# GELU and SwiGLU expert layers: softmax exponential by tanh behind the first activations, two norms in one pass, a constant matrix built at another place

**Profiler page.** One profiled execution on the slowest core, in us unless ns is written; L12 is line 12 of the kernel. 1 busy time (PEld: TensorE's weight loads), 2 busy tenths in 40 slices (PEclk: granted clock), 3 DMA queues, 4 the chain that ended last, 5 costly groups with the idle time before them and its releaser, 6 DMA issues. The chain is left out here.

```text
span 906.2 us, 13800 instructions; the slowest of 8 cores (890.3 to 906.2 us)
## 1 busy us (share of the span) xinstructions
PE 797.6 (88%) x4595; PEld 571.3 (63%) x4595; DVE 559.8 (62%) x1425; ACT 436.9 (48%) x1022; POOL 242.2 (27%) x290
## 2 busy tenths in 40 slices
PE   4879999877999999979979998798789978987978
PEld 2436665556883466658856764598557747854757
DVE  4557667744447766554476873723768857755954
ACT  2458777417730366547476633201467503216942
POOL 1000000003317444533279620220496400000000
PEclk9657669797999999989999999658899998987999
DMA  5468999313450000021061203000403021110001
GB/s 141 159 212 239 322 309 320 113 30 114 139 167 35 0 2 2 2 70 47 1 184 47 76 1 111 1 1 1 113 18 88 17 71 37 53 29 0 3 1 35
DMA packets 32104, 75.05 MB, mean 83 GB/s; under 512 B 5009, under 2 KB 16289, under 8 KB 29730
## 3 DMA queue, kind: packets, MB, share of 16 engines
q1 hardware_dynamic: 32034, 74.16, 26.6%
HBM read 53.05 MB, written 21.10 MB: 82 GB/s over the span
## 5 line engine op out<-in xcount | busy, mean ns | idle before, releaser
L77 PE MATMUL bank<-parts 128*128 128x512 f32 (+1 forms) x346 | 143.2, 414 | 21.2 <-ACT arena L621 8.8
L81 PE MATMUL bank<-parts 128*128 128x512 f32 (+1 forms) x346 | 135.0, 390 | 0.2
L78 PE MATMUL bank<-parts 128*128 128x512 f32 (+1 forms) x346 | 134.6, 389 | 0.0
L1294 ACT ACTIVATE arena<-arena,small 128x512 f32<-128x512 f32 (+3 forms) x160 | 104.5, 654 | 62.0 <-DVE small L1281 61.4
L219 POOL TENSOR_TENSOR rstd<-var,mhalf 128x4 f32<-128x4 f32 (+1 forms) x15 | 14.5, 968 | 392.6 <-DVE var L205 392.6
L1281 DVE CUSTOM_DVE_ANT_0 arena<-bank,arena 128x512 f32<-128x512 f32 (+3 forms) x128 | 74.6, 584 | 51.9 <-PE bank L1268 41.0
L1326 PE MATMUL bank<-mats,arena 128*128 128x128 f32 x544 | 96.7, 313 | 2.1 <-ACT arena L1294 1.2
L77 PEld LDWEIGHTS bank<-parts 128*128 128x128 f32 x346 | 67.5, 195 | 46.9 <-issue 15.4
L1326 PEld LDWEIGHTS bank<-mats,arena 128*128 128x128 f32 x544 | 65.5, 155 | 39.2 <-issue 26.9
L1340 DVE COPY arena<-bank 128x512 f32<-128x512 f32 (+2 forms) x112 | 70.3, 629 | 10.4 <-PE bank L1326 10.2
L81 PEld LDWEIGHTS bank<-parts 128*128 128x128 f32 x346 | 67.1, 194 | 15.3 <-DVE parts L488 1.0
(11 more groups left out here) (316 smaller groups left out, 1506.3 us busy)
## 6 DMA issues: line engine op xcount, KB each, us to landing
shift<-arena SPq DMA_DIRECT2D x16, 1280.0 KB, 9.7
arena<-shift SPq DMA_DIRECT2D x16, 1024.0 KB, 10.1
arena<-in_l_w SPq DMA_DIRECT2D x68, 192.0 KB, 3.9
arena<-in_l_w SPq DMA_DIRECT2D x16, 514.0 KB, 5.1
arena<-in_l_w SPq DMA_DIRECT2D x9, 384.0 KB, 3.6
arena<-in_l_qk SPq DMA_DIRECT2D x8, 258.0 KB, 2.7
stacks<-in_stacks SPq DMA_DIRECT2D x1, 1280.0 KB
arena<-in_l_w SPq DMA_DIRECT2D x9, 128.0 KB, 2.4
```

The source lines that it names most:

```text
L77: pe.matmul(out, wh, xh, start=start, stop=False)
L78: pe.matmul(out, wl, xh, start=False, stop=False)
L81: return pe.matmul(out, wh, xl, start=False, stop=stop)
L1294: eng.activation(sc, sc, ACT.Exp, scale=-1.0, bias=self.at(self.stats, i), accum_out=self.sum_of(i)).then_inc(s.exp, 1)
```

**Old kernel.**

- median of 2 runs: 909.55 us (907.15 to 911.95)
- time of the profiled execution: 908.12 us
- its span, slowest core: 906.2 us (the cores: 890.3 to 906.2)
- PE busy: 797.6 us, 88%
- DVE busy: 559.8 us, 62%
- ACT busy: 436.9 us, 48%
- POOL busy: 242.2 us, 27%
- granted clock of TensorE, by core: 0.900 to 0.922

**Task.**

```python
def _L1_ffn_ref(x, w1, b1, w2, b2, w3, b3, gate_w, gate_b):      # 8 experts, hidden 256, top 2
    gate_weights = jax.nn.softmax(x @ gate_w + gate_b, axis=-1)
    topk_vals, topk_idx = jax.lax.top_k(gate_weights, TOP_K)
    h = jax.nn.gelu(jnp.einsum('bse,neh->bsnh', x, w1) + b1, approximate=False)
    h = jax.nn.gelu(jnp.einsum('bsnh,nhk->bsnk', h, w2) + b2, approximate=False)
    expert_out = jnp.einsum('bsnh,nhe->bsne', h, w3) + b3
    gathered = jnp.take_along_axis(expert_out, topk_idx[..., None], axis=2)
    return jnp.sum(topk_vals[..., None] * gathered, axis=2)

def _L3_ffn_ref(x, ln_scale, ln_bias, gate_w, Wg, Wu, Wd, sWg, sWu, sWd):
    ...
    xn = (xf - mu) * jax.lax.rsqrt(var + LN_EPS) * ln_scale + ln_bias
    probs = jax.nn.softmax(xn @ gate_w.T, axis=-1)
    tk_probs, tk_idx = jax.lax.top_k(probs, TOP_K)
    tk_probs = tk_probs / (jnp.sum(tk_probs, axis=-1, keepdims=True) + EPS)
    ...
    out = _swiglu(xf, sWg, sWu, sWd)          # silu(x @ wg) * (x @ wu) @ wd
    for e in range(NUM_EXPERTS):
        out = out + w[:, e:e + 1] * _swiglu(xf, Wg[e], Wu[e], Wd[e])

x = x + 0.5 * _L0_ffn_ref(_layernorm(x), ...);  x = x + _L0_attn_ref(_layernorm(x), ...);  x = x + 0.5 * _L0_ffn_ref(...)
x = x + 0.5 * _L1_ffn_ref(_layernorm(x), ...);  x = x + _L1_attn_ref(_layernorm(x), ...);  x = x + 0.5 * _L1_ffn_ref(...)
x = x + 0.5 * _L2_ffn_ref(_layernorm(x), ...);  x = x + _L2_attn_ref(_layernorm(x), ...);  x = x + 0.5 * _L2_ffn_ref(...)
x = x + 0.5 * _L3_ffn_ref(_layernorm(x), ...);  x = x + _L3_attn_ref(_layernorm(x), ...);  x = x + 0.5 * _L3_ffn_ref(...)
```

**Modification.**

`take_table` runs one element-wide activation at the head of a call. The softmax's exponential is computed as tanh(z/2), and `softmax_out` turns it into exp(z) = (1 + t) / (1 - t) with three VectorE operations. In the GELU call that activation follows the first expert's GELUs. In SwiGLU, `NormPair` takes the statistics once, computes both powers in one GpSimd operation and scales twice; the second set of transposes goes between the gate and up products of the first expert, and the first expert's hidden product moves behind the logits on VectorE. `Selector` moves behind the second GELU call, and `OwnFirst` writes its result in place.

```diff
--- before.py
+++ after.py
@@ -108,9 +108,10 @@
         self.w2 = sb("w2", [P, 1024])
         self.stats = sb("stats", [P, TB, 6])
         self.mv = sb("mv", [P, TB, 2])
-        self.var = sb("var", [P, TB])
-        self.rstd = sb("rstd", [P, TB])
-        self.mhalf = sb("mhalf", [P, TB])
+        self.var = sb("var", [P, 2 * TB])
+        self.rstd = sb("rstd", [P, 2 * TB])
+        self.mhalf = sb("mhalf", [P, 2 * TB])
+        self.warm = sb("warm", [P, 1])
         self.small = sb("small", [P, 64])
         self.gates = [sb(f"gate{i}", [P, 64]) for i in range(4)]
         self.arena = sb("arena", [P, ARENA])
@@ -160,6 +161,10 @@
         for _ in range(n):
             pe.matmul(bank[:, :], self.idle[:, 0:P], self.idle[:, :], start=True, stop=True)
 
+    def take_table(self, act, function):
+
+        act.activation(self.warm[:, :], self.mhalf[:, 0:1], function)
+
     def mat(self, name):
         return self.mats[:, MATS.index(name), :]
 
@@ -217,6 +222,50 @@
         m, nt = self.m, self.tiles
         eng.wait_ge(m.ln_var, self.n + 1)
         eng.tensor_tensor(m.rstd[:, 0:nt], m.var[:, 0:nt], m.mhalf[:, 0:nt], ALU.pow).then_inc(m.ln_rstd, 1)
+
+
+class NormPair:
+
+
+    def __init__(self, m, src, dst, dst2, tiles):
+        self.m, self.src, self.dst, self.dst2, self.tiles = m, src, dst, dst2, tiles
+        self.n, self.first = m.n_ln, m.n_norm
+        halves = tiles // HALF
+        self.other = namedtuple("Other", "first tiles dst")(self.first + halves, tiles, dst2)
+        m.n_ln += 1
+        m.n_norm += 2 * halves
+
+    def dve_first(self, eng, ch):
+        m, nt = self.m, self.tiles
+        for t in range(nt):
+            last = eng.bn_stats(m.stats[:, t, :], self.src[:, t, :])
+        ch.link(last)
+        for t in range(nt):
+            last = eng.bn_aggr(m.mv[:, t, :], m.stats[:, t, :])
+        ch.link(last)
+        eng.tensor_scalar(m.var[:, nt:2 * nt], m.mv[:, 0:nt, 1], 1 + LN_EPS, LN_EPS * LN_EPS, ALU.mult, ALU.add)
+        eng.tensor_scalar(m.var[:, 0:nt], m.mv[:, 0:nt, 1], 1.0, LN_EPS, ALU.mult, ALU.add).then_inc(m.ln_var, 1)
+
+        eng.wait_ge(m.ln_rstd, self.n + 1)
+        self.scale(eng, self.dst, 0)
+        eng.wait_ge(m.ln_norm, self.first + nt // HALF)
+
+    def dve_other(self, eng):
+        self.scale(eng, self.dst2, self.tiles)
+        eng.wait_ge(self.m.ln_norm, self.first + 2 * (self.tiles // HALF))
+
+    def scale(self, eng, dst, at):
+        m = self.m
+        for t in range(self.tiles):
+            last = eng.tensor_scalar(dst[:, t, :], self.src[:, t, :], m.mv[:, t, 0:1], m.rstd[:, at + t:at + t + 1],
+                                     ALU.subtract, ALU.mult)
+            if t % HALF == HALF - 1:
+                last.then_inc(m.ln_norm, 1)
+
+    def pool(self, eng):
+        m, n = self.m, 2 * self.tiles
+        eng.wait_ge(m.ln_var, self.n + 1)
+        eng.tensor_tensor(m.rstd[:, 0:n], m.var[:, 0:n], m.mhalf[:, 0:n], ALU.pow).then_inc(m.ln_rstd, 1)
 
 
 class Turn:
@@ -388,9 +437,14 @@
 
 
 def softmax_out(eng, ch, m, nt):
+
     sm, rc = m.small[:, 16:16 + nt], m.small[:, 32:32 + nt]
     e3 = m.gates[1][:, 0:nt * NE].rearrange("p (t e) -> p t e", e=NE)
     p3 = m.gates[2][:, 0:nt * NE].rearrange("p (t e) -> p t e", e=NE)
+    tanh, upper = m.gates[1][:, 0:nt * NE], m.gates[2][:, 0:nt * NE]
+    ch.link(eng.tensor_scalar(upper, tanh, -1.0, 1.0, ALU.mult, ALU.add))
+    ch.link(eng.reciprocal(upper, upper))
+    ch.link(eng.scalar_tensor_tensor(out=tanh, in0=tanh, scalar=1.0, in1=upper, op0=ALU.add, op1=ALU.mult))
     ch.link(eng.tensor_reduce(sm, e3, AX.X, ALU.add))
     ch.link(eng.reciprocal(rc, sm))
     ch.link(eng.tensor_tensor(p3, e3, rc.unsqueeze(2).to_broadcast([P, nt, NE]), ALU.mult))
@@ -599,6 +653,7 @@
 
     def act(self, eng):
         m, s = self.m, self.s
+        m.take_table(eng, ACT.Gelu)
         order = self.order()[:self.FIRST]
         early = self.FIRST if self.call else 1
         for e, i in order[:early]:
@@ -606,8 +661,6 @@
         self.turn.act(eng)
         for e, i in order[early:]:
             self.high(eng, e, i)
-        eng.wait_ge(s.exp_in, 1)
-        eng.activation(m.gates[1][:, 0:TB * NE], m.gates[0][:, 0:TB * NE], ACT.Exp).then_inc(s.exp, 1)
 
         def gelus(e, which):
             ready, done, h, at = [(s.h1_ready, s.gelu1, self.h1, 0), (s.h2_ready, s.gelu2, self.h2, 2)][which]
@@ -627,6 +680,8 @@
                     eng.activation(self.h1h[:, slot, :], h[:, slot, :], ACT.Copy).then_inc(s.h1_high, 1)
 
         gelus(0, 0)
+        eng.wait_ge(s.exp_in, 1)
+        eng.activation(m.gates[1][:, 0:TB * NE], m.gates[0][:, 0:TB * NE], ACT.Tanh, scale=0.5).then_inc(s.exp, 1)
         self.high(eng, 2, 0)
         gelus(1, 0)
         for e in range(NE):
@@ -653,10 +708,9 @@
             (TB * NE * NE,), (S,))
         self.wh, self.wl, xh, xl = m.carve((NE + 1, 2 * HID), (NE + 1, 2 * HID), (S,), (S,), of=m.parts)
         self.xh, self.xl = xh[:, 0:self.n], xl[:, 0:self.n]
-        self.norm = Norm(m, m.x, m.xn, tiles)
+        self.norm = NormPair(m, m.x, m.xn, m.xn2, tiles)
         self.turn = Turn(m, self.norm, [(m.xt[:, :], None, None), (xh, None, None)])
-        self.norm2 = Norm(m, m.x, m.xn2, tiles, twice=True)
-        self.turn2 = Turn(m, self.norm2, [(self.xa, "l3_s", "l3_b")])
+        self.turn2 = Turn(m, self.norm.other, [(self.xa, "l3_s", "l3_b")])
 
     def sync(self, eng):
         m, s = self.m, self.s
@@ -683,7 +737,6 @@
 
     def pool(self, eng):
         self.norm.pool(eng)
-        self.norm2.pool(eng)
 
     def split_weights(self, eng, e):
 
@@ -698,11 +751,11 @@
 
     def dve(self, eng, ch):
         m, s, nt = self.m, self.s, self.tiles
-        self.norm.dve(eng, ch)
+        self.norm.dve_first(eng, ch)
         self.split_weights(eng, 0)
         self.turn.wait(eng)
         eng.tensor_tensor(self.xl, m.xt[:, 0:self.n], self.xh.bitcast(F32), ALU.subtract).then_inc(s.x_split, 1)
-        self.norm2.dve(eng, ch)
+        self.norm.dve_other(eng)
         self.split_weights(eng, 1)
 
         def hidden(e):
@@ -713,8 +766,6 @@
                 eng.wait_ge(s.silu, 2 * e + j + 1)
                 eng.tensor_tensor(self.h[:, e % 2 * 2 + j, 0:self.n], self.sg[:, j, 0:self.n],
                                   m.bank[2 + j][:, 0:self.n], ALU.mult).then_inc(s.h_ready, 1)
-
-        hidden(0)
 
         eng.wait_ge(s.const, 32)
         eng.wait_ge(s.logits, 1)
@@ -722,6 +773,7 @@
         z3 = z.rearrange("p (t e) -> p t e", e=NE)
         ch.link(eng.tensor_copy(z, m.bank[4][:, 0:nt * NE]))
         softmax_in(eng, ch, m, z3, nt, s.exp_in)
+        hidden(0)
         eng.wait_ge(s.exp, 1)
         p3 = softmax_out(eng, ch, m, nt)
         rank = m.gates[3][:, 0:nt * NE].rearrange("p (t e) -> p t e", e=NE)
@@ -760,6 +812,8 @@
 
             after(eng, s.h_ready, 2 * e)
             for half, bank in ((0, 0), (1, 2)):
+                if e == 0 and half == 1:
+                    self.turn2.pe(eng)
                 for j in range(2):
                     at = half * HID + j * P
                     last = product(eng, m.bank[bank + j][:, 0:self.n],
@@ -785,7 +839,6 @@
         self.turn.pe(eng, 20 if self.call else ENTERING)
         self.turn.wait(eng)
         up(0)
-        self.turn2.pe(eng)
         eng.wait_ge(s.const, 32)
         self.turn2.wait(eng)
         for t in range(nt):
@@ -806,12 +859,13 @@
                 after(eng, s.h_ready, 2 * (e - 1) + j + 1)
                 eng.activation(self.sg[:, j, 0:self.n], m.bank[j][:, 0:self.n], ACT.Silu).then_inc(s.silu, 1)
 
+        m.take_table(eng, ACT.Silu)
         self.turn.act(eng)
+        self.turn2.act(eng)
         silus(0)
-        self.turn2.act(eng)
         eng.wait_ge(s.exp_in, 1)
         z = slice(0, self.tiles * NE)
-        eng.activation(m.gates[1][:, z], m.gates[0][:, z], ACT.Exp).then_inc(s.exp, 1)
+        eng.activation(m.gates[1][:, z], m.gates[0][:, z], ACT.Tanh, scale=0.5).then_inc(s.exp, 1)
         for e in range(1, NE + 1):
             silus(e)
 
@@ -2410,9 +2464,8 @@
         first, second = m.own[:, 0:1], m.own[:, 1:2]
         eng.tensor_scalar(front, a, first, None, ALU.mult)
         ch.link(eng.tensor_scalar(back, a, second, None, ALU.mult))
-        eng.scalar_tensor_tensor(out=front, in0=b, scalar=second, in1=front, op0=ALU.mult, op1=ALU.add)
-        ch.link(eng.scalar_tensor_tensor(out=back, in0=b, scalar=first, in1=back, op0=ALU.mult, op1=ALU.add))
-        ch.link(eng.tensor_copy(m.x[:, :, :], m.xn[:, :, :]))
+        ch.link(eng.scalar_tensor_tensor(out=a, in0=b, scalar=second, in1=front, op0=ALU.mult, op1=ALU.add))
+        ch.link(eng.scalar_tensor_tensor(out=b, in0=b, scalar=first, in1=back, op0=ALU.mult, op1=ALU.add))
 
     def none(self, eng):
         pass
@@ -2422,7 +2475,7 @@
 
 LAYERS = [
     lambda m: [MixFfn(m, 0), RelativeAttention(m), MixFfn(m, 1)],
-    lambda m: [GeluMoe(m, 0), RotaryAttention(m), Selector(m), GeluMoe(m, 1)],
```

(1 more changed line is left out.)

**Effect.** The edit saved 0.64% of the run time.

The changed kernel took 905.96 us (median of 43 runs) against 911.69 us (42 runs of the kernel before, taken beside them). The ratio is 0.9936, with a 95% interval of 0.9915 to 0.9957: 5.8 us less, between 3.9 and 7.7. The ratio leaves out slow executions, in most of which one half of the chip showed a lower granted clock, while the medians are over all. The profiled execution has a span of 901.6 us on its slowest core (885.2 to 901.6 over the cores); PE is busy for 797.4 us, DVE 562.4, ACT 433.2, POOL 241.8, hardly changed.

The account below looks back on a forecast made before the run. The heads of the four touched calls were taken as bound by chains between engines, with TensorE waiting. 8.2 + 1.0 - 1.0 + 0.3 = 8.5 us less, from 909.55 to 901.0 us, 8 times in 10 between 895.5 and 906.0.

Parts of the forecast that it names:

- the waits at the heads of the two GELU calls: GELU heads: 3.5 of TensorE's 4.39 us wait go in each call, 1.2 more at the second's norm power; together 8.2.
- a better clock: GELU calls: with shorter waits the matmuls after them may run at full clock instead of half, about half a microsecond each.
- a loss of 1.0 in the first SwiGLU call: First SwiGLU call: hidden product and three small operations join the first down product's chain, logits come earlier; about 1 us lost.
- 0.3 gained in the second: Second SwiGLU call, of half width: the same changes gain about 0.3 us.
- table load and order: GELU gate: table taken earlier and exponential behind the first GELUs together save 3.5 of 4.39 us in each call.
- The selection matrix: Second GELU call: its 7.04 us on GpSimd delay the norm's power, VectorE waits 2.23 us; moving it saves 1.2.
- the other side's case: Gate's longer VectorE chain delays the second expert's hidden split, denser matmuls get less clock; GELU gain given back, 912 us.
- the forecast's own terms: First SwiGLU call: hidden product 1.28 us and three small operations 0.8 lost, logits about 0.7 us earlier.

**Why the prediction was right, and which terms were off.**

The prediction said 8.5 us less, as a sum of 8.2 us from the waits at the heads of the two GELU calls, 1.0 from a better clock there, a loss of 1.0 in the first SwiGLU call and 0.3 gained in the second. Measured were 5.8 us less (3.9 to 7.7; ratio 0.9936), and 7.9 when the four calls are read by themselves in one profile of each kernel. That 7.9 lies so near 8.5 is in part luck: the GELU calls brought 1.7 us less than forecast and the second SwiGLU call 1.1 more.

**The main cause is the order in the GELU gate.** Before, the first expert's products lay ready while ScalarE waited for the gate's logits, took the exponential and loaded a table, and TensorE stood 4.39 us for its banks. With only the plain exponential moved behind the first expert's GELUs (and the GELU table taken at entry) the two GELU calls came down by 2.9 and 3.2 us; the changed kernel as a whole brought 3.3 and 4.2.

**Tanh was not what paid.** The prediction counted table load and order together. In the second call tanh left at the old place, ahead of the GELUs, gained 1.1 us; tanh behind the GELUs gained 2.4; the exponential there, with two more table loads, 3.2. In the first call the three gained 2.3, 3.1 and 2.9 us, which does not tell them apart, as its cores lie 3 to 5 us from each other. The two more loads were not free: on five of eight cores TensorE waited 1.41 us for the GELU behind them and 1.07 for a split on GpSimd, 2.5 us in all, against the 2.0 us of the wait for the split on three cores with tanh. The exponential's lead of 0.8 us in the second call is not shorter waiting; it goes with a granted clock of 0.98 over that call instead of 0.96, as mean of the cores. What the three operations of tanh cost in the GELU calls stays open. The trace gives 1.28 us to a load, and the next GELU starts 1.30 us after the load began. The Trainium skill ("ScalarE: Activation LUTs", What ACT_TABLE_LOAD costs) gives the same 1283 ns and adds a drain of about 1380 ns to each switch; no such drain shows here behind a load, and the measurement decides.

**The selection matrix was sized right.** Predicted were 1.2 us from the norm's power. With the matrix moved and nothing else the second GELU call took 1.3 us less (0.9 on five of its cores, 2.0 on three), and VectorE's wait went from 2.23 to 1.14 us.

**The step that the sum left out: the new wait for the second expert's split.** For the GELU calls 9.2 us were forecast, with the clock, and 7.5 came. The prediction named what would take gain back, the gate's chain on VectorE in front of the second expert's hidden split, but as the other side's case only, and put nothing for it into the sum. The traces have it: TensorE waits 2.0 us for that split on all cores in the second call and 0.4 to 2.6 us on six of them in the first. With the split moved ahead of the ranking the second call fell from 62.0 to 59.2 us; the first went from 62.3 to 61.3, which its cores' spread does not secure. The other half of that case, that denser matmuls would be granted less clock, did not come: the granted clock over the two calls rose, from 0.92 to 0.95 and from 0.95 to 0.99.

**The clock, half a microsecond in each call, was put too high in the first and too low in the second.** In the first call TensorE's waits fell from 8.5 to 5.4 us (mean of the cores, waits over 0.25 us), which leaves next to nothing of the 3.3 for the clock. In the second the waits explain 2.8 of 4.2 us: 1.1 at the norm's power, 3.7 at the banks (4.39 to 0.68), less the 2.0 of the new wait. The 1.4 that are left are put down to the clock by difference. They would be more without the new wait, behind which the granted clock was 0.62 on one core and 1.00 on another, and the cores split into 62.7 and 61.1 us. Without the wait all eight took 59.2.

**SwiGLU, first call: the size was met, partly by luck.** Predicted 1.0 lost, measured 1.0, though the forecast's own terms (1.28 and 0.8 lost, 0.7 gained) add up to 1.4, and another profile of the same SwiGLU code gave 57.5 us instead of 57.0. The logits came 0.6 us earlier (their copy 11.5 instead of 12.2 us behind the first statistic); between that copy and the softmax's sum lie 2.6 instead of 0.9 us, from the hidden product between them and the three operations, 0.82; so the first down product came 1.0 us later, at 18.5 instead of 17.5. The prediction did not name a second effect: the second expert's products now wait 2.08 us for the late hidden product. On most cores TensorE's waits over the call went from 7.2 to 8.1 us. With the exponential back and the three operations gone the call took 0.9 us less at equal clock, so tanh cost about the whole loss; the mean fell further, to 55.5 us, and five cores were also granted more clock (0.97 instead of 0.94). The double norm and the moved transposes were not run apart.

**SwiGLU, second call: right in direction, too small.** Predicted 0.3 gained, measured 1.4 in the mean. About 0.7 of it is the shorter head: the first down product comes 13.52 instead of 14.26 us behind the first statistic, the same on every core within 0.03. The rest is put down to the clock. Before, six cores took 39.0 us and two 37.65; after, six took 36.9 and two 38.25. In the 5 us behind the start of the down product the granted clock was 0.66 on a 39.0 us core before and 1.00 on a 36.9 us core after. How many cores fall on which level is chance in part: in four more profiles with this call unchanged between none and six of the eight were on the lower one, and the mean ran from 38.0 to 39.1 us. The part beyond the head is therefore not secured.

**Outside the four calls.** Writing `OwnFirst`'s result in place saved 0.34 us ahead of the first SwiGLU call; the prediction had no term for it.

**Left open.** The whole program gained about 2 us less than its four touched stages did in one profile each. Untouched stages moved between profiles by more than that (the linear attention's mean from 78.8 to 83.3 us over eight profiles), and no run here says whether the change has a hand in it.

**What to carry to other kernels.**

Look first at the order in an engine's queue: an activation that waits for a late result belongs behind the work that is already ready, even at the price of more table loads. Here two more loads brought a wait of 1.4 us of their own, and the call was still 3.2 us shorter. A trick that saves a load (here tanh for exp) has to be priced by the operations that it puts on the other engine's chain, 0.9 us in the first SwiGLU call. And when a wait at a head goes, look for the next thing that the bottleneck engine needs and put its supply in front of longer, later work in the same queue.

**What the runs showed of the hardware.**

- VectorE was held up by GpSimd: a 128x256 tensor-tensor operation that takes 0.42 us on VectorE took 1.40 while a 128x512 one ran on GpSimd (401.74 to 403.11 us), and ended 0.28 us behind it; with the ranking moved, another such one took 1.52. GpSimd's own operation took 1.37 us there, against 1.26 to 1.28 where VectorE hardly worked beside it. The Trainium skill ("GPSIMD Engine Reference", 1. Specifications) states that GpSimd's SBUF interface is shared with VectorE, with contention for operations that have two SBUF inputs; the traces agree for these operations. The first of tanh's three operations, 128x32 with one input, was held up as well: 0.72 us beside a GpSimd operation in the second GELU call (398.71 us), 0.17 in SwiGLU.
- After one and the same wait of TensorE (2.01 and 2.02 us) the granted clock was full on one core and 0.62 on another, and the stage took 1.6 us more there. A wait of this length is therefore worth more than itself in the mean over cores: taking it away brought 2.0 us on the cores that had kept the full clock, 3.6 on the others and 2.8 in the mean.
